# Gated attention stack: splitting the division of a softmax over heads between VectorE and GpSimd, and joining the last stages by block

## The chip, the cores and the metric

The kernel runs on one core of a Trainium2 chip. The metric is the device time of one execution in microseconds; lower is better. The core has five engines with queues of their own: TensorE (PE, matrix products, with a queue PEld for weight loads), VectorE (DVE), ScalarE (ACT), GpSimd (POOL) and SyncE (SP, which issues DMAs). They meet only at semaphores.

## The reference, cut to what matters

Four pairs of a cross attention and a feed-forward layer act on x (2048 tokens, 256 features). The change touches the last attention (L3), whose softmax runs over the 16 heads and not over the keys, and the last feed-forward layer:

```python
# L3 attention: H = 16 heads of 16 features, 1601 keys
scores = einsum('bhqd,bhkd->bhqk', qh, kh) / sqrt(16)
attn = softmax(scores, axis=1)          # over the heads
heads = einsum('bhqk,bhkd->bhqd', attn, vh)
x = x + tanh(g_xattn[3]) * (_merge_heads(heads) @ Wo.T)
# L3 feed-forward, on h = layernorm(x)
scale = maximum(act_scale, 1e-05)
x_int = clip(round(h / scale), -127, 127)
x = x + tanh(g_ffn[3]) * ((x_int * scale) @ (ternary_weight - 1).T + bias)
```

## The kernel before

The program is a row of phases. A phase is a block in which each engine has its own hand-written instruction list; between phases all engines meet at a barrier, and SP clears the phase's semaphores. All is stored with features on partitions, in `xT` (the running sum) and `hT` (work), each 128 partitions x 2 x 2048.

**The loop over heads** (`attention_over_heads`) walks 16 tiles of 128 queries by 13 tiles of keys (12 of 128, one of 65 rows): 208 units. One unit is the 16 score blocks of 128 keys x 128 queries, in two halves of eight heads. For unit u:

- PE computes the scores of a half into one of three PSUM slots (`scores`, L2410). A slot is free again when ACT has taken the exponential of the half that was in it.
- DVE takes the maximum over the 16 heads (`maximum`): one reduction of 2048 elements where the two halves lie in slots side by side (L2480, two units of three), else two of 1024 and a small one (L2485, L2491).
- PE subtracts the maximum from the scores in PSUM with a negated identity (`subtract`, L2421), ACT takes the exponential to SBUF (L2465), POOL adds the 16 heads pairwise in four steps (L2518, L2522).
- DVE inverts the sum (L2497) into a PSUM bank and multiplies all 16 heads by it (`normalise`, L2501, 2048 elements a partition). PE multiplies with the values (`values`, L2433), ACT takes the result out once per query tile (L2455), SP stores it to `hT`.

What sets the order are the lists themselves. DVE's is: maximum(u+2), reciprocal(u), multiplication(u). PE's is: subtract(u), the scores of halves 2u+3 and 2u+4, values(u-3). Scores of half 2u+3 wait for the exponential of unit u's first half, and maximum(u+1) waits for those scores. So from the end of maximum(u) a ring leads over PE, ACT and PE to maximum(u+1), while DVE does a reciprocal and a multiplication.

**The last stages** are separate phases over all four blocks of 512 tokens: the output projection (`out_l3`, in fp32, DVE adds to `xT` at L2534), a layer norm (L232 to L291), the rounding to integers on the whole of `hT` (L2565 to L2575, DVE), the ternary product in fp32 (L373, ACT takes it out at L2577), the gated addition (L1476) and one store of 2 MB (L2636).

Of the kernel before, what the change touches and what calls it, by code (L numbers as in the profile page):

```python
# [2312 lines left out]
def attention_over_heads(nc, C, q_scr, heads_kv, out, later):  # L2313
# [10 lines left out]
    LAG, E_SLOTS = 3, 5  # L2324
    SUM_OPS = 4
    with ExitStack() as held:
# [6 lines left out]
        s_a = tile(nc, held, "sum_a", [P, 2, 8, QW])  # L2333
        o_sb = tile(nc, held, "o_heads", [P, TW])
# [4 lines left out]
        with phase(  # L2339
                nc, "q_in0", "q_in1", "s_psum", "half_max", "max_done", "less_max", "exp_done", "sum_step", "inverted",  # L2340
                "p_done", "pv_done", "o_ready", "stored", "later_in") as (
                block, q_in0, q_in1, s_psum, half_max, max_done, less_max, exp_done, sum_step, inverted,
                p_done, pv_done, o_ready, stored, later_in):
# [55 lines left out]
            def _(pe):  # L2399
# [49 lines left out]
            @block.scalar  # L2449
            def _(act):  # L2450
                def take_out(n):
                    act.wait_ge(pv_done, KT * (n + 1))
# [4 lines left out]
                for u in range(UNITS):
                    kw = rows_of(u)
                    if u % KT == LAG + 1 and u > KT:
                        take_out(u // KT - 1)  # L2460
                    if u >= E_SLOTS:
                        act.wait_ge(pv_done, u - E_SLOTS + 1)
                    for half in range(2):
                        act.wait_ge(less_max, 2 * u + half + 1)
                        act.activation(e_st[0:kw, u % E_SLOTS, HP * half:HP * half + HP, :], half_unit(u, half),  # L2465
                                       ACT.Exp).then_inc(exp_done, 1)
                take_out(Q_TILES - 1)

            @block.vector
            def _(dve):  # L2470
# [22 lines left out]
                def normalise(u):  # L2493
# [17 lines left out]
            def _(pool):  # L2511
                for u in range(UNITS):
# [19 lines left out]
def out_l3(nc, C, w_o):  # L2532
    linear(nc, C.hT, w_o, C.ps, DC,
           lambda eng, bank, m, t: eng.scalar_tensor_tensor(  # L2534
               out=C.xT[:, m, t], in0=bank, scalar=C.gates[:, 3:4], in1=C.xT[:, m, t],
               op0=ALU.mult, op1=ALU.add))


def ffn_l2_and_xattn_l3(nc, C, A, W):
    with ExitStack() as held:  # L2540
        w_o = tile(nc, held, "w_o_last", [P, DC, D])
        with ExitStack() as inner:
            heads_kv = HeadTiles(nc, inner)
            ffn_l2(nc, C, A, W, heads_kv)
            xattn_l3(nc, C, A, W, heads_kv, [(w_o[:, :, :], features(A["L3_xattn_Wo"]))])
        out_l3(nc, C, w_o)


def ffn_l3(nc, C, A, W):

    top = 127.0
    with ExitStack() as held:
        w_i = tile(nc, held, "w_int", [P, DC, D], I32)
        w = tile(nc, held, "w_ternary", [P, DC, D])
        bias = tile(nc, held, "bias", [P, DC])
        y = tile(nc, held, "ffn_out", [P, DC, T])
        scale = tile(nc, held, "act_scale", [P, 2])
        with nc.allow_non_contiguous_dma("bias vector, one feature a partition"):
            layer_norm(nc, C, C.xT, C.hT, loads=[(w_i[:, :, :], features(A["L3_ffn_ternary_weight"])), (bias[:, :], column(A["L3_ffn_bias"])),
                 (scale[:, 0:1], A["L3_ffn_act_scale"].partition_broadcast(P))])  # L2560
        with phase(nc, "step") as (block, step):
            @block.vector
            def _(dve):
                h = C.hT[:, :, :]
                dve.tensor_copy(w[:, :, :], w_i[:, :, :]).then_inc(step, 1)  # L2565
                dve.tensor_scalar(scale[:, 0:1], scale[:, 0:1], 1e-5, None, ALU.max).then_inc(step, 1)
                dve.wait_ge(step, 2)
                dve.tensor_scalar(w[:, :, :], w[:, :, :], 1.0, None, ALU.subtract)
                dve.reciprocal(scale[:, 1:2], scale[:, 0:1]).then_inc(step, 1)
                dve.wait_ge(step, 3)  # L2570
                dve.tensor_scalar(h, h, scale[:, 1:2], top, ALU.mult, ALU.min).then_inc(step, 1)
                dve.wait_ge(step, 4)
                dve.tensor_scalar(h, h, -top, MAGIC, ALU.max, ALU.add).then_inc(step, 1)
                dve.wait_ge(step, 5)
                dve.tensor_scalar(h, h, MAGIC, scale[:, 0:1], ALU.subtract, ALU.mult).then_inc(step, 1)  # L2575
        linear(nc, C.hT, w, C.ps, DC,
               lambda eng, bank, m, t: eng.activation(y[:, m, t], bank, ACT.Identity, bias=bias[:, m:m + 1]),  # L2577
               on_scalar=True)
        add_gated(nc, C, y, 7)
# [43 lines left out]
STAGES = [xattn_l0, ffn_l0, xattn_l1, ffn_l1, xattn_l2, ffn_l2_and_xattn_l3, ffn_l3]  # L2623


def flamingo_kernel(nc, A, out):
    _uses.clear()
    with ExitStack() as held:
# [4 lines left out]
        with phase(nc, "stored") as (block, stored):  # L2633
            @block.sync
            def _(sp):
                sp.dma_start(features(out), C.xT[:, :, :]).then_inc(stored, 16)  # L2636
                sp.wait_ge(stored, 16)
# [14 lines left out]
```

## Time and profile before

| | us |
|---|---|
| median of 3 runs | 5288.85 (5288.84 to 5291.36) |
| the profiled execution | 5289.07, its span 5287.4 |
| the loop over heads, first to last multiplication | 4024.0 to 5196.4 |
| PE busy (share of the span) | 4323.0 (82%) |
| DVE | 3629.5 (69%) |
| ACT | 2183.8 (41%) |
| POOL | 1916.1 (36%) |

The shares are over the whole program, most of which the change leaves alone. The loop over heads takes the fifth from 4000 us on. A share by stretch is read from the rows below. The granted clock is given as a part of 2.4 GHz: 1.00 is 2.4 GHz, 0.50 is 1.2 GHz, and a value between is a mean over a stretch with both.

### The profile page before, as it was taken

The numbers are of one execution on the slowest core, as the hardware profiler recorded it, in microseconds if no ns is written. First come the engines' busy times: TensorE is split into PE (matmuls) and PEld (weight loads), VectorE is DVE, ScalarE is ACT, GpSimd is POOL, SyncE is SP. The second block draws the span as 40 slices with busy tenths as digits, with TensorE's granted clock in tenths as the row PEclk, the third lists the DMA queues.
The fourth block names the chain that finished last, engine by engine and source line by source line (L and its number), as shares of the span: only waits on it lengthen the run. The fifth ranks groups of instructions, "written<-read, shape, count | busy, mean of one in ns | idle before, by whom it ended". The sixth has DMA issues, their size and how long they took to land. (4 is left out here: it accounts for less than half of the span.)

```text
span 5287.4 us, 69100 instructions
## 1 busy us (share of the span) xinstructions
PE 4323.0 (82%) x25928; PEld 1876.0 (35%) x25928; DVE 3629.5 (69%) x5046; ACT 2183.8 (41%) x3346; POOL 1916.1 (36%) x1127
## 2 busy tenths in 40 slices
PE   6899996637899787797999999978996777777775
PEld 2333332213222335442333333334443444444443
DVE  6788885564777221247888888733227999999995
ACT  1677775202466422353555555521113333333331
POOL 0000000110344100003666666620005888888882
PEclk8999998868899898897999999988997777777777
DMA  3111000002100002233020200035001000000000
GB/s 124 35 29 30 14 11 22 0 0 65 37 16 10 20 5 96 85 146 95 21 53 21 52 21 21 9 133 104 0 2 36 9 6 9 9 9 6 9 6 20
DMA packets 192698, 184.67 MB, mean 35 GB/s; under 512 B 67181, under 2 KB 165445, under 8 KB 191756
## 3 DMA queue, kind: packets, MB, share of 16 engines
q1 hardware_dynamic: 188236, 172.24, 12.1%
q10 hardware_dynamic: 4160, 8.39, 0.4%
q8 instruction: 192, 3.15, 0.2%
q14 instruction: 110, 0.90, 0.1%
HBM read 114.09 MB, written 59.87 MB: 33 GB/s over the span
## 5 line engine op out<-in xcount | busy, mean ns | idle before, releaser
L1383 ACT ACTIVATE a2e_st<-ps,fp_cols 128x512 f32<-128x512 f32 (+1 forms) x832 | 529.4, 685 | 470.5 <-PE ps L1237 467.4
L2465 ACT ACTIVATE e_heads<-ps 128x1024 f32<-128x1024 f32 (+1 forms) x416 | 403.0, 1020 | 775.6 <-PE ps L2421 775.6
L1154 POOL TENSOR_TENSOR a2acc<-a2acc,a2e_st 128x1536 f32<-128x1536 f32 (+1 forms) x176 | 619.3, 3519 | 262.4 <-ACT a2e_st L1383 259.2
L2518 POOL TENSOR_TENSOR sum_a<-e_heads 128x1024 f32<-128x1024 f32 (+1 forms) x208 | 488.8, 2350 | 520.5 <-ACT e_heads L2465 519.8
L1016 DVE TENSOR_REDUCE a2mx_part<-ps 128x1 f32<-128x512 f32 (+1 forms) x1024 | 532.7, 565 | 92.4 <-PE ps L998 90.9
L2522 POOL TENSOR_TENSOR sum_a<-sum_a 128x512 f32<-128x512 f32 (+5 forms) x624 | 509.0, 816 | 48.9
L2501 DVE TENSOR_TENSOR e_heads<-e_heads,ps 128x2048 f32<-128x2048 f32 (+1 forms) x208 | 475.6, 2287 | 7.1
L1237 PE MATMUL ps<-a2q_st,a2k_st 128*128 128x512 f16 (+3 forms) x1664 | 472.1, 382 | 4.9 <-PEq L69 4.9
L1016 DVE TENSOR_REDUCE a0mx_part<-ps 128x1 f32<-128x512 f32 (+1 forms) x768 | 401.8, 567 | 89.6 <-PE ps L998 86.4
L2410 PE MATMUL ps<-q_heads,k_heads 96*128 96x128 bf16 (+1 forms) x3328 | 313.1, 253 | 177.9 <-ACT e_heads L2465 163.9
L2421 PE MATMUL ps<-max_top,neg_identb 128*128 128x512 bf16 (+1 forms) x832 | 299.9, 498 | 135.8 <-DVE max_top L2491 91.3
L1265 PE MATMUL ps<-a2e_st,a2v_st 128*64 128x512 f32 (+1 forms) x1664 | 404.6, 607 | 1.2 <-ACT a2e_st L1383 0.8
L998 PE MATMUL ps<-a0k_st,a0q_st 102*128 102x512 bf16 (+1 forms) x1024 | 333.2, 353 | 52.8 <-DMA a0q_st<-with_padding 24.0
L2410 PEld LDWEIGHTS ps<-q_heads,k_heads 96*128 96x128 bf16 (+1 forms) x3328 | 237.2, 115 | 343.6 <-ACT e_heads L2465 314.5
L998 PE MATMUL ps<-a2k_st,a2q_st 128*128 128x512 f16 (+1 forms) x1024 | 326.7, 347 | 25.8 <-DVE a2k_st L1115 14.2
L2480 DVE TENSOR_REDUCE max_top<-ps 128x128 bf16<-128x2048 f32 (+1 forms) x139 | 318.3, 2290 | 25.3 <-PE ps L2410 23.2
L1016 DVE TENSOR_REDUCE a1mx_part<-ps 128x1 f32<-128x512 f32 (+1 forms) x512 | 258.9, 567 | 94.5 <-PE ps L998 93.3
L1383 ACT ACTIVATE a1e_st<-ps,fp_cols 128x512 f32<-128x512 f32 (+1 forms) x416 | 257.7, 686 | 135.0 <-PE ps L1237 133.2
L1237 PE MATMUL ps<-a0q_st,a0k_st 99*128 99x512 bf16 (+1 forms) x832 | 301.6, 387 | 13.7 <-PEq L69 5.1
L1531 POOL PARTITION_ALL_REDUCE q_stat<-q_stat x1 | 0.4, 377 | 836.2 <-DVE q_stat L1520 836.2
L2433 PE MATMUL ps<-e_heads,v_heads 128*32 128x128 f32 x6656 | 292.3, 331 | 6.2 <-DVE e_heads L2501 6.2
L1154 DVE TENSOR_TENSOR a2acc<-a2acc,a2e_st 128x512 f32<-128x512 f32 (+1 forms) x176 | 239.7, 1362 | 79.8 <-ACT a2e_st L1383 79.7
(381 smaller groups left out, 6833.8 us busy)
## 6 DMA issues: line engine op xcount, KB each, us to landing
w<-in_L_ffn_w SPq DMA_DIRECT2D x16, 1024.0 KB, 7.4
a2q_st<-scr_q SPq DMA_DIRECT2D x45, 256.0 KB, 4.8
scr_k<-k_part SPq DMA_DIRECT2D x32, 256.0 KB, 2.4
scr_q<-q_part SPq DMA_DIRECT2D x32, 256.0 KB, 2.4
scr_o<-a2on SPq DMA_DIRECT2D x32, 256.0 KB, 2.3
attended<-scr_o ACTq DMA_DIRECT2D x4, 2048.0 KB, 22.7
a2k_st<-scr_k SPq DMA_DIRECT2D x9, 800.5 KB, 11.7
scr_v<-values SPq DMA_DIRECT2D x26, 256.0 KB, 2.4
```

What stands on the lines that cost most here:

```text
L998: pe.matmul(C.ps[:, SMAX + count % SMAX_N, 0:chunk_cols(c)], q_st[0:max_rows, s % Q_SLOTS, 0, j, d * P:(d + 1) * P], k_st[0:max_rows, s // ...
L1016: last = dve.tensor_reduce(to, src, AX.X, ALU.max)
L1154: eng.tensor_tensor(a, first, e_st[0:kw, t % E_SLOTS, heads_, :], ALU.add).then_inc(mine, 1)
L1237: last = pe.matmul(to, k_st[0:r, s // TB % 2, ch, j, ks], q_st[0:r, s % Q_SLOTS, ch, j, :], start=ch == 0, stop=ch == m_chunk)
L1265: last = pe.matmul(C.ps[64 * (j % 2):64 * (j % 2) + 64, PV + n, :], v[:, j, :], e[:, j, :], **flags)
L1383: last = act.activation(to, src, ACT.Exp, scale=exp_scale[0:kw, :])
L2410: last = pe.matmul(to[:, i, :], k_st[0:R, h, kt * P:kt * P + kw], q_st[0:R, n % 2, h, :], start=i % HG == 0, stop=True, skip_group_check=True)
L2465: act.activation(e_st[0:kw, u % E_SLOTS, HP * half:HP * half + HP, :], half_unit(u, half), ACT.Exp).then_inc(exp_done, 1)
L2480: dve.tensor_reduce(m, all_heads(u), AX.XY, ALU.max).then_inc(max_done, 1)
L2501: dve.tensor_tensor(e, e, r, ALU.mult).then_inc(p_done, 1)
L2518: pool.tensor_tensor(a, e[:, 0:8, :], e[:, 8:16, :], ALU.add).then_inc(sum_step, 1)
L2522: pool.tensor_tensor(a[:, 0:n, :], a[:, 0:n, :], a[:, n:2 * n, :], ALU.add).then_inc(sum_step, 1)
```

## The change

In the loop over heads:

- DVE writes the inverse to SBUF (`r_sb`) instead of PSUM. ACT copies it to the PSUM bank (`copy_inverse`), two units behind its exponentials.
- DVE multiplies 15 heads of unit u-1 (1920 elements) after the reciprocal of unit u. POOL multiplies the sixteenth head of unit u-2 (128 elements) behind the first addition of unit u.
- The exponentials have six slots instead of five, and PE takes the values four units behind instead of three. `values` waits for DVE's and POOL's part.

Behind the loop, projection, layer norm, rounding, ternary product, addition and store are one phase, in which the four blocks follow each other; the weights load during the loop. The ternary product takes bf16 weights and integers; the scale moves into ACT's evacuation, and ACT does the last step of the rounding.

DVE at the end of the loop before (L2480 maximum of the last unit, L2497 reciprocal, L2501 multiplication):

```order
L2480 TENSOR_REDUCE max_top<-ps 65x128
L2497 RECIPROCAL ps<-sum_a 128x128
L2501 TENSOR_TENSOR e_heads<-e_heads,ps 128x2048
L2497 RECIPROCAL ps<-sum_a 128x128
L2501 TENSOR_TENSOR e_heads<-e_heads,ps 128x2048
L2497 RECIPROCAL ps<-sum_a 65x128
L2501 TENSOR_TENSOR e_heads<-e_heads,ps 65x2048
```

The same place now (L2513 reciprocal, L2521 multiplication):

```order
L2493 TENSOR_REDUCE max_top<-ps 65x128
L2513 RECIPROCAL inverse_sb<-sum_a 128x128
L2521 TENSOR_TENSOR e_heads<-e_heads,ps 128x1920
L2513 RECIPROCAL inverse_sb<-sum_a 128x128
L2521 TENSOR_TENSOR e_heads<-e_heads,ps 128x1920
L2513 RECIPROCAL inverse_sb<-sum_a 65x128
L2521 TENSOR_TENSOR e_heads<-e_heads,ps 128x1920
L2521 TENSOR_TENSOR e_heads<-e_heads,ps 65x1920
```

The instructions of a unit keep their places, but the multiplication behind a reciprocal now belongs to the unit before, so the last one (65 rows) has a whole multiplication ahead of it.

POOL before, the last additions of the last unit but one and the whole last unit:

```order
L2522 TENSOR_TENSOR sum_a<-sum_a 128x128
L2518 TENSOR_TENSOR sum_a<-e_heads 65x1024
L2522 TENSOR_TENSOR sum_a<-sum_a 65x512
L2522 TENSOR_TENSOR sum_a<-sum_a 65x256
L2522 TENSOR_TENSOR sum_a<-sum_a 65x128
```

The same place now, to the end of the loop (L2548 and L2554 are the additions, L2540 the sixteenth head):

```order
L2548 TENSOR_TENSOR sum_a<-e_heads 65x1024
L2540 TENSOR_TENSOR e_heads<-e_heads,inverse_sb 128x128
L2554 TENSOR_TENSOR sum_a<-sum_a 65x512
L2554 TENSOR_TENSOR sum_a<-sum_a 65x256
L2554 TENSOR_TENSOR sum_a<-sum_a 65x128
L2540 TENSOR_TENSOR e_heads<-e_heads,inverse_sb 128x128
L2540 TENSOR_TENSOR e_heads<-e_heads,inverse_sb 65x128
```

One instruction of 128 elements has come between the first addition and the other three.

DVE in the last stages before, from the end of the layer norm on:

```order
L277 TENSOR_TENSOR hT<-hT,ps 128x2x512 x2
L67 UNCONDITIONAL_BRANCH
L2562 UNCONDITIONAL_BRANCH
L2565 CAST w_ternary<-w_int 128x512
L2566 TENSOR_SCALAR act_scale<-act_scale 128x1
L2568 TENSOR_SCALAR w_ternary<-w_ternary 128x512
L2569 RECIPROCAL act_scale<-act_scale 128x1
L2571 TENSOR_SCALAR hT<-hT,act_scale 128x4096
L2573 TENSOR_SCALAR hT<-hT 128x4096
L2575 TENSOR_SCALAR hT<-hT,act_scale 128x4096
```

DVE in the last stages now, in the second pass of its list (L2664 adds the projection, L261 to L277 are the layer norm, L2670 and L2672 the rounding, L2677 the final addition):

```order
L261 TENSOR_TENSOR hT<-xT,ps 128x2x512
L269 RECIPROCAL ln_rstd<-ln_std 128x128
L2664 SCALAR_TENSOR_TENSOR xT<-ps,gates,xT 128x2x512
L277 TENSOR_TENSOR hT<-hT,ps 128x2x512
L2670 TENSOR_SCALAR hT<-hT,act_scale 128x2x512
L2672 TENSOR_SCALAR hT<-hT 128x2x512
L2677 SCALAR_TENSOR_TENSOR xT<-ffn_out,gates,xT 128x2x512
```

Before, each of these lines ran through all four blocks in a phase of its own.

The diff, cut:

```diff
-    LAG, E_SLOTS = 3, 5
+    LAG, E_SLOTS = 4, 6
+    MOST = heads - 1
+        r_sb = tile(nc, held, "inverse_sb", [P, 2, QW])
             def inverse(u):
-                at = (u % 2) * QW
-                return C.ps[0:rows_of(u), RB, at:at + QW]
+                return C.ps[0:rows_of(u), RB, 0:QW]
# PE, values(u)
-                    pe.wait_ge(p_done, u + 1)
+                    pe.wait_ge(most_done, u + 1)
+                    pe.wait_ge(rest_done, u + 1)
# ACT
+                def copy_inverse(u):
+                    kw = rows_of(u)
+                    act.wait_ge(inverted, u + 1)
+                    if u:
+                        act.wait_ge(most_done, u)
+                    act.activation(inverse(u), r_sb[0:kw, u % 2, :], ACT.Copy).then_inc(copied, 1)
...
+                    if u >= 2:
+                        copy_inverse(u - 2)
# DVE
-                    dve.reciprocal(inverse(u), s_a[0:kw, u % 2, 0, :]).then_inc(inverted, 1)
-                    dve.wait_ge(inverted, u + 1)
-                    e = e_st[0:kw, u % E_SLOTS]
-                    r = inverse(u).rearrange("p (a q) -> p a q", a=1).to_broadcast([kw, heads, QW])
-                    dve.tensor_tensor(e, e, r, ALU.mult).then_inc(p_done, 1)
+                    if u >= 2:
+                        dve.wait_ge(copied, u - 1)
+                        dve.wait_ge(rest_done, u - 1)
+                    dve.reciprocal(r_sb[0:kw, u % 2, :], s_a[0:kw, u % 2, 0, :]).then_inc(inverted, 1)
+                def scale_most(u):
+                    dve.wait_ge(copied, u + 1)
+                    e = e_st[0:kw, u % E_SLOTS, 0:MOST, :]
+                    r = inverse(u).rearrange("p (a q) -> p a q", a=1).to_broadcast([kw, MOST, QW])
+                    dve.tensor_tensor(e, e, r, ALU.mult).then_inc(most_done, 1)
...
-                    normalise(u)
+                    invert(u)
+                    if u:
+                        scale_most(u - 1)
+                scale_most(UNITS - 1)
# POOL
+                def scale_rest(u):
+                    pool.wait_ge(inverted, u + 1)
+                    e = e_st[0:kw, u % E_SLOTS, MOST:heads, :]
+                    r = r_sb[0:kw, u % 2, :].rearrange("p (a q) -> p a q", a=1).to_broadcast([kw, heads - MOST, QW])
+                    pool.tensor_tensor(e, e, r, ALU.mult).then_inc(rest_done, 1)
# last stages: PE's list (project, mean, ternary: one block each)
+                project(0)
+                project(1)
+                mean(0)
+                for b in range(TB):
+                    if b + 1 < TB:
+                        mean(b + 1)
+                    N.variance(pe, C, sems, b)
+                    if b + 2 < TB:
+                        project(b + 2)
+                    N.spread_out(pe, C, sems, b)
+                    if b:
+                        ternary(b - 1)
+                ternary(TB - 1)
# last stages: DVE
+                def quantise(b):
+                    h = C.hT[:, :, N.cols(b)]
+                    dve.wait_ge(scaled, b + 1)
+                    dve.tensor_scalar(h, h, L.scale[:, 1:2], top, ALU.mult, ALU.min).then_inc(limited, 1)
+                    dve.wait_ge(limited, b + 1)
+                    dve.tensor_scalar(h, h, -top, MAGIC, ALU.max, ALU.add).then_inc(shifted_up, 1)
# last stages: ACT's list (round_off writes bf16 integers, take_out the product)
+                N.square(act, sems, 0)
+                for b in range(TB):
+                    if b + 1 < TB:
+                        N.square(act, sems, b + 1)
+                    N.root(act, C, sems, b)
+                    if b:
+                        round_off(b - 1)
+                        take_out(b - 1)
+                round_off(TB - 1)
+                take_out(TB - 1)
# last stages: SP
+                for b in range(TB):
+                    sp.wait_ge(x_final, b + 1)
+                    sp.dma_start(features(out)[:, :, N.cols(b)], C.xT[:, :, N.cols(b)]).then_inc(stored, 16)
```

`project(b)` waits for the addition of block b-1, since it reuses two PSUM banks.

## Rows read from the trace of the kernel before

**Rows 1.** Busy time by stretch (us, engines, TensorE clock, DMA share, GB/s).

```profile
4300.00:4500.00 200.00, 150.78 (x1822) 90.00 (x1823) 195.87 (x130) 69.28 (x73) 168.57 (x142) 0.78 0.04 8
...
5198.00:5287.00 89.00, 48.42 (x208) 23.21 (x208) 32.12 (x30) 12.84 (x18) 0.00 (x0) 0.79 0.08 29
```

**Rows 2.** One line of the program: the multiplication L2501.

```profile
L2501 DVE TENSOR_TENSOR e_heads<-e_heads,ps x208: 2282/2286/2289, 4024.0 to 5196.4; 128x2048 f32<-128x2048 f32 x96, 65x2048 f32<-65x2048 f32 x8
```

**Rows 3.** Timeline of three units in the loop over heads (start, us, work, [idle before]).

```profile
4425.40 1.89 PE L2421 MATMUL ps<-max_top,neg_identb 128*128 128x512 bf16 x4 [0.31 <-DVE max_top L2491]
...
4427.61 1.95 PE L2410 MATMUL ps<-q_heads,k_heads 96*128 96x128 bf16 x16 [0.32 <-ACT e_heads L2465]
...
4428.68 2.29 DVE L2480 TENSOR_REDUCE max_top<-ps 128x128 bf16<-128x2048 f32 x1
...
4431.36 1.42 PE L2421 MATMUL ps<-max_top,neg_identb 128*128 128x512 bf16 x4
...
4434.18 2.29 DVE L2480 TENSOR_REDUCE max_top<-ps 128x128 bf16<-128x2048 f32 x1
...
4434.45 2.35 POOL L2518 TENSOR_TENSOR sum_a<-e_heads 128x1024 f32<-128x1024 f32 x1 [0.89 <-ACT e_heads L2465]
...
4436.38 0.95 DVE L2497 RECIPROCAL ps<-sum_a 128x128 f32<-128x128 f32 x1
...
4436.53 1.04 PE L2421 MATMUL ps<-max_top,neg_identb 128*128 128x512 bf16 x4 [0.46 <-DVE max_top L2480]
4436.88 2.61 POOL L2522 TENSOR_TENSOR sum_a<-sum_a 128x512 f32<-128x512 f32 x3
...
4437.37 2.29 DVE L2501 TENSOR_TENSOR e_heads<-e_heads,ps 128x2048 f32<-128x2048 f32 x1
...
4439.45 2.35 POOL L2518 TENSOR_TENSOR sum_a<-e_heads 128x1024 f32<-128x1024 f32 x1
4439.57 2.35 DVE L2485 TENSOR_REDUCE max_half<-ps 128x128 bf16<-128x1024 f32 x2
...
4442.29 0.95 DVE L2497 RECIPROCAL ps<-sum_a 128x128 f32<-128x128 f32 x1
...
4442.43 1.04 PE L2421 MATMUL ps<-max_top,neg_identb 128*128 128x512 bf16 x2 [1.57 <-DVE max_top L2491]
```

**Rows 4.** Busy time by stretch, two stretches inside those units and behind.

```profile
4422.40:4432.00 9.60, 8.96 (x94) 5.58 (x93) 9.35 (x9) 1.94 (x2) 7.99 (x6) 0.50 0.01 2
4432.40:4442.20 9.80, 5.93 (x102) 3.76 (x100) 9.72 (x7) 3.88 (x4) 8.52 (x8) 1.00 0.00 0
```

**Rows 5.** Groups by line and shape, 4000 to 5209 us.

```profile
L2522 POOL TENSOR_TENSOR sum_a<-sum_a 128x512 f32<-128x512 f32 x192 | 242.9, 1265 | 15.1
...
L2522 POOL TENSOR_TENSOR sum_a<-sum_a 128x128 f32<-128x128 f32 x192 | 87.3, 455 | 15.0
```

**Rows 6.** Timeline of the end of the loop and the last projection.

```profile
5195.42 0.96 DVE L2497 RECIPROCAL ps<-sum_a 65x128 f32<-65x128 f32 x1 [1.65 <-POOL sum_a L2522]
...
5209.48 16.13 PE L373 MATMUL ps<-hT,w_o_last 128*128 x32 [8.79 <-DVEq L378]
...
5215.46 0.75 DVE L2534 SCALAR_TENSOR_TENSOR xT<-ps,gates,xT 128x512 f32 x1 [1.31 <-PE ps L373]
```

**Rows 7.** Groups by line and shape, 5209 us to the end.

```profile
L261 DVE TENSOR_TENSOR hT<-xT,ps 128x1024 f32<-128x1024 f32 x4 | 4.8, 1191 | 3.2 <-PE ps L232 3.2
...
L1476 DVE SCALAR_TENSOR_TENSOR xT<-ffn_out,gates,xT 128x2048 f32<-128x2048 f32 x2 | 4.6, 2347 | 18.6 <-PEq L69 18.6
...
L2571 DVE TENSOR_SCALAR hT<-hT,act_scale 128x4096 f32<-128x4096 f32 x1 | 2.4, 2353 | 0.0
...
L291 ACT ACTIVATE ln_std<-ps,eps 128x128 f32<-128x128 f32 x4 | 1.4, 358 | 0.5 <-PE ps L244 0.5
```

**Rows 8.** Timeline: the last store.

```profile
5280.22 0.39 SPq L2636 DMA_DIRECT2D out_xT<-xT  x1
```

**Rows 9.** Waits of the DMA queue, 5190 to 5287 us (total, times, longest).

```profile
SPq L67 <- DMA out_xT<-xT: 6.0, 1, 6.0
```

More of the change, by code:

```diff
@@ L2529, in xattn_l3, with __init__, loads, last_stages @@
     attention_over_heads(nc, C, W["q256"], heads_kv, C.hT, later)
[L2532 to L2539, printed above, removed]
+class LastWeights:
+    def __init__(self, nc, held):
+        self.w_o = tile(nc, held, "w_o_last", [P, DC, D])
+        self.w_int = tile(nc, held, "w_int", [P, DC, D], I32)
+        self.bias = tile(nc, held, "bias_last", [P, DC])
+        self.scale = tile(nc, held, "act_scale", [P, 2])
+    def loads(self, A):
+        return [(self.w_o[:, :, :], features(A["L3_xattn_Wo"])), (self.w_int[:, :, :], features(A["L3_ffn_ternary_weight"])),
+                (self.bias[:, :], column(A["L3_ffn_bias"])),
+                (self.scale[:, 0:1], A["L3_ffn_act_scale"].partition_broadcast(P))]
+def last_stages(nc, C, A, W, out):
     with ExitStack() as held:
-        w_o = tile(nc, held, "w_o_last", [P, DC, D])
+        L = LastWeights(nc, held)
         with ExitStack() as inner:
@@ L2562, in _ @@
             @block.vector
             def _(dve):
[L2564 to L2578, printed above, removed]
@@ new lines, in finish @@
+                def finish(b):
+                    x = C.xT[:, :, N.cols(b)]
+                    dve.wait_ge(y_ready, b + 1)
+                    dve.scalar_tensor_tensor(out=x, in0=y[:, b % 2], scalar=C.gates[:, 7:8], in1=x,
+                                             op0=ALU.mult, op1=ALU.add).then_inc(x_final, 1)
+                dve.memset(magic[:, :], -MAGIC)
+                dve.tensor_scalar(w[:, :, :], L.w_int[:, :, :], 1, None, ALU.subtract)
+                dve.tensor_scalar(L.scale[:, 0:1], L.scale[:, 0:1], 1e-5, None, ALU.max).then_inc(prepared, 1)
@@ new lines, in _ @@
+                dve.wait_ge(prepared, 1)
+                dve.reciprocal(L.scale[:, 1:2], L.scale[:, 0:1]).then_inc(prepared, 1)
+                dve.wait_ge(prepared, 2)
+                add(0)
+                add(1)
+                N.center(dve, C, sems, 0)
+                for b in range(TB):
+                    if b + 1 < TB:
+                        N.center(dve, C, sems, b + 1)
+                    N.invert(dve, sems, b)
+                    if b + 2 < TB:
+                        add(b + 2)
+                    N.scale(dve, C, sems, b)
+                    quantise(b)
+                    if b:
+                        finish(b - 1)
@@ new lines, in _, with round_off, take_out @@
+                finish(TB - 1)
+            @block.scalar
+            def _(act):
+                def round_off(b):
+                    act.wait_ge(shifted_up, b + 1)
+                    if b >= 2:
+                        act.wait_ge(product_ready, b - 1)
+                    act.activation(ints[:, b % 2], C.hT[:, :, N.cols(b)], ACT.Identity, bias=magic[:, :]).then_inc(ints_ready, 1)
+                def take_out(b):
+                    act.wait_ge(product_ready, b + 1)
+                    if b >= 2:
+                        act.wait_ge(x_final, b - 1)
+                    for m in range(DC):
+                        last = act.activation(y[:, b % 2, m, :], C.bank(PRODUCT + m), ACT.Identity, scale=L.scale[:, 0:1],
+                                              bias=L.bias[:, m:m + 1])
+                    last.then_inc(y_ready, 1)
+                N.square(act, sems, 0)
+                act.wait_ge(prepared, 2)
+                for b in range(TB):
+                    if b + 1 < TB:
+                        N.square(act, sems, b + 1)
+                    N.root(act, C, sems, b)
+                    if b:
+                        round_off(b - 1)
+                        take_out(b - 1)
+                round_off(TB - 1)
+                take_out(TB - 1)
@@ L2632, in flamingo_kernel @@
             stage(nc, C, A, W)
[L2633 to L2637, printed above, removed]
+        last_stages(nc, C, A, W, out)
 def kernel(**inputs):
```

73 lines of the change are left out of this document (56 added, 17 removed).

## The prediction

> **What bounds the kernel now.** I first read the busy time by stretch [rows 1]: in the loop over heads DVE is busy for 195.9 of 200 us, POOL for 168.6, PE for 150.8, at a mean granted clock of 0.78. DVE sets the pace, but POOL is not far behind. The line of the multiplication gives the pace: 208 units, the first at 4024.0, the last at 5196.4, so 1172.4/207 = 5.664 us a unit [rows 2].
>
> The timeline shows what such a unit consists of [rows 3]. On DVE, from start to start: the one-piece maximum 2.20 (4434.18 to 4436.38), reciprocal 0.99 (to 4437.37), multiplication 2.20 (to 4439.57); in each third unit the maximum in two halves takes 2.72 (4439.57 to 4442.29). So DVE alone would need 5.39 for two units of three and 5.91 for the third, 5.56 on average. The missing 0.10 is a wait ahead of a maximum. It is seen where PE stands at half clock: subtraction to subtraction is 4425.40 to 4431.36, 5.96 us without a pause but one of 0.32, while in the part at full clock PE has gaps of 0.46 and 1.57. The clock rows belong to these stretches: 0.50 with PE busy 8.96 of 9.60, and 1.00 with 5.93 of 9.80 [rows 4]. The mean of 0.78 means that PE stands at 1.2 GHz for 44% of the time. In these parts PE, not DVE, sets the end of a unit.
>
> The three units of the timeline take 17.03 us (4425.40 to 4442.43).
>
> **The loop, part by part.**
>
> DVE, elements: 1920 instead of 2048. Between 1024 elements (1191 ns, a line of the layer norm with one operand in PSUM too [rows 7]) and 2048 (2286 [rows 2]) an element costs 1.07 ns, so 128 fewer save 0.14 us.
>
> DVE, dependence: the reciprocal was followed 0.99 us later by a multiplication that waited for it, 0.04 more than its 0.95. A DVE instruction that waits for nothing starts 0.08 to 0.09 before the end of the one ahead: multiplication 2.29, the next 2.20 later; maximum 2.29, the next 2.20 later [rows 3]. The multiplication now uses an older inverse, so 0.12 more is saved. Its inverse was copied by ACT almost a unit earlier, and the copy (0.36, the nearest row is an activation of 128x128 from PSUM [rows 7]) lies in ACT's idle time: ACT is busy for 69 of 200 us [rows 1]. The copy waits for a multiplication that ends before the next maximum, hence before ACT's next exponential can be due. Bounds for 0.12: 0, and 0.12.
>
> The Trainium skill (VectorE: DVE Perf Modes, The DRAIN you can't avoid) says that a semaphore between chained VectorE instructions costs nothing extra; by it only the 0.14 would be saved. This trace disagrees: +0.04 with the wait, -0.08 without.
>
> DVE alone so comes to 2.20+0.87+2.06 = 5.13 and 2.72+0.87+2.06 = 5.65, on average 5.30.
>
> POOL: without a wait one unit follows the other after 5.00 us (4434.45+2.35+0.08 is 4436.88; 4436.88+2.61-0.04 is 4439.45; 2.43+2.57 = 5.00 [rows 3]). The sixteenth head is one more instruction of 128 elements, of which the addition takes 0.455 [rows 5]. It waits for nothing late, and separates two dependent instructions whose gap of 0.08 goes. So 5.00+0.455-0.04-0.04-0.08 = 5.30. With the gap kept it is 5.50. No row shows POOL's multiplication; bounds are 0.455 and that of four times the elements, 1.265 [rows 5]; I take the first, its row has the same shape.
>
> PE: nothing is added. At half clock a unit stays 5.96. Laid through the three units of rows 3, with the same clock: subtraction at 0 (4425.40), the next maximum can start at 3.28 as before, since PE leads to it, the next subtraction at 5.96 by PE, the maximum after it at 8.78 (4434.18). From there DVE leads at full clock: 5.13 instead of 5.39, so the next at 13.92, and the closing subtraction at 16.78 instead of 17.03. That is 5.59 a unit. The other way: at half clock 44% of the time 5.96 a unit, else 5.30, gives 1/(0.44/5.96+0.56/5.30) = 5.57; the same formula gives 5.73 for before, 0.07 more than measured, so it is rather 5.50. I take 5.55, between. Ends: 5.30 (PE never in the way) and 5.66 (no gain).
>
> Saved: (5.664-5.55) x 208 = 24 us; ends 76 and 0.
>
> **The ends of the loop.** Before, the last reciprocal started at 5195.42, and one multiplication followed [rows 6]. Now the multiplication of the unit before lies between (2.15), then the copy (0.36 and a handoff of 0.1), and POOL's last sum comes 0.46 later; 0.14 is saved on the last multiplication. Cost 2.9, with the query tiles' change (ACT's evacuation behind one more copy) 3. If that delays the values at each of 15 tiles by the copy's 0.36, it is 8.
>
> **The last stages.** Before: from the first projection at 5209.48 to the end of the span at 5287.4, 77.9 us [rows 6]. In it DVE is busy for 32, PE for 48 of the 89 us [rows 1]; the rest are engines that wait for a whole phase. Now, block by block, from the first matmul:
>
> First projection 6.0 (5209.48 to 5215.46, at half clock [rows 6]); addition 1.3 (between 1191 ns for 1024 elements and half of 2347, with its fixed part [rows 7]); project(1) waits for it, 3.4 at full clock (24 of the 32 instructions end in the 10.2 us up to 5225.61 [rows 6]); mean 1.9; centring 1.2; square, variance and handoffs 1.9; project(2) 3.4: 19.1. Behind it DVE has left: six additions of 1.28 = 7.7, four scalings and two centrings of 1.19 = 7.1, eight roundings of 0.7 (a quarter of 2353 with a fixed part) = 5.6, three reciprocals of 0.95 = 2.9, together 23.3. Laying the three lists beside each other I find 8.5 of waits in it, most for the last two blocks' ternary product and evacuation, which nothing covers. That makes 51. PE is mostly idle there, so I expect half clock in part: 4.5 more (from bounds of 0, and of 9 if all small products double). Then issue and last store: the 2 MB store landed 6.0 us after its wait began [rows 9], 7.2 after 5280.22 [rows 8] to the end of the span; a quarter of it is estimated at 3.5 (ends 2 and 6). 51+4.5+3.5 = 59, so 19 saved; ends 12 (waits twice as long) and 26. The final product goes from fp32 to bf16, which removes about three quarters of its PE time; it is in the 51.
>
> **Sum.** -24+3-19 = -40. The sum is against the profiled execution, 5289.07 (span 5287.4); the median of the runs is 5288.85, 0.2 less. So 5249.
>
> **Rivals.**
>
> *PE gets out of the way* (20%). DVE and POOL come to 5.30 both. If the shorter units keep PE denser and so at full clock for longer, the loop approaches 5.38 (half clock for 15% of the time in the same formula): 59 saved, -59+3-19 = -75, 5214. For it: at full clock PE's gaps were 0.46 and 1.57 and shrink by 0.26 [rows 3]. Against: in the first half of rows 4 PE was 93% busy and stayed at half clock for nearly 10 us.
>
> *The loop keeps its pace* (15%). The half-clock parts shift until PE leads in all units, at 5.66. Then -16: 5273. For it: two of the three steps of the ring above did not move at all.
>
> *The wait costs nothing* (4%). Then DVE alone needs 5.42 and the formula above gives 5.65, less the same 0.07 5.58, and the ends of the PE part keep it near 5.60: 13 saved, with the ends -29: 5260. It is the page's rule above: by the Trainium skill (VectorE: DVE Perf Modes) this is the case, and the rows of the wait speak against it.
>
> *POOL becomes the bound* (5%), the other side. All of DVE's list waits for POOL's sums, once a unit. If the multiplication by a repeated operand takes POOL as long as an addition of 512 elements, a unit is 5.30+0.81 = 6.11 us: 93 lost in the loop, +77 in all, 5366. It decides from 0.455+0.36 = 0.82 us for the instruction on in the loop; in the whole from 0.89 (the 16 us saved elsewhere are 0.08 a unit), and from 0.95 it is slower by over 0.2%. For it: POOL has idle time of only 31 in 200 us [rows 1]. Against: addition and multiplication of one shape should differ little, and DVE's reciprocal in SBUF has one input only.
>
> *The last stages don't get shorter* would cost 19 and leave 5268; it is inside the range.
>
> **How the numbers follow.** 55% for the forecast, 20, 15, 4 and 5% for the rivals, 1% for others. A measurement of this kernel tells about 0.2%, 10.6 us, from no change. All but the rival on POOL, and a small part of the third (a loop at 5.66 with a poor end), are faster by more: 0.92 faster, 0.04 the same, 0.04 slower. The range runs from the first rival's edge, 5214, to the second's, 5274.
>
> **What would show it.** Per unit: L2521 at 2.15 and starting 0.87 after L2513; L2540 at 0.46; the first and last multiplication 5.55 x 207 = 1149 us apart; waits of the maximum L2493 for PE grown to over 0.2 a unit; the ends of the clock levels as before. Wrong would be: L2513 waiting for POOL in most units, a copy L2464 that DVE waits for, a mean clock under 0.7. In the last stages: from the first projection to the end 59 us, no phase between, the last store short. If the loop's pace is over 5.66, the prediction is wrong in its main step.

## The result, and the profile after

The changed kernel takes 5201.74 us (median of 5 runs, 5195.83 to 5204.86), the kernel before beside it 5289.79 (5288.84 to 5293.39): 88 us less, ratio 0.9826 with a 95% interval of 0.9815 to 0.9837. The forecast was 5249, with a range of 5214 to 5274. The direction was right; the gain is 2.2 times the forecast, and the time lies outside the range.

In the profiled execution after the change the span is 5201.6 us, and this line of its page has the busy time of each engine.

```profile
PE 4206.5 (81%) x25898; PEld 1821.2 (35%) x25912; DVE 3561.7 (68%) x5049; ACT 2244.6 (43%) x3558; POOL 1990.6 (38%) x1335
```

By stretch (as [rows 1]: length, PE, PEld, DVE, ACT and POOL busy, granted clock, DMA):

```profile
4300.00:4500.00 200.00, 139.93 (x1972) 86.88 (x1968) 198.13 (x139) 85.24 (x117) 193.32 (x189) 0.91 0.04 9
5125.00:5201.00 76.00, 43.92 (x242) 21.64 (x236) 34.90 (x35) 17.46 (x23) 1.99 (x4) 0.70 0.08 30
```

In the loop POOL is now busy for 193.3 of 200 us, which is all but its handoffs, and the mean granted clock rose from 0.78 to 0.91, so PE is at 1.2 GHz for 18% of this stretch instead of 44% (over the 188 units used below: 18% instead of 42%). The multiplication, as [rows 2]:

```profile
L2521 DVE TENSOR_TENSOR e_heads<-e_heads,ps x208: 2087/2094/2149, 4034.8 to 5129.6; 128x1920 f32<-128x1920 f32 x96, 65x1920 f32<-65x1920 f32 x8
```

The 188 units between the 13th and the 201st multiplication take 5.304 us each, against 5.684 in the same units before; this figure is called the pace below. (The 5.664 of the prediction included the end of the loop, where the maxima are over.) Three units, as [rows 3]:

```profile
4423.31 0.94 DVE L2513 RECIPROCAL inverse_sb<-sum_a 128x128 f32<-128x128 f32 x1
...
4423.45 1.04 PE L2422 MATMUL ps<-max_top,neg_identb 128*128 128x512 bf16 x4 [1.24 <-DVE max_top L2504]
...
4424.17 2.10 DVE L2521 TENSOR_TENSOR e_heads<-e_heads,ps 128x1920 f32<-128x1920 f32 x1
...
4426.18 2.27 DVE L2493 TENSOR_REDUCE max_top<-ps 65x128 bf16<-65x2048 f32 x1
...
4426.93 2.36 POOL L2548 TENSOR_TENSOR sum_a<-e_heads 128x1024 f32<-128x1024 f32 x1
4428.37 0.94 DVE L2513 RECIPROCAL inverse_sb<-sum_a 128x128 f32<-128x128 f32 x1
...
4429.23 2.09 DVE L2521 TENSOR_TENSOR e_heads<-e_heads,ps 128x1920 f32<-128x1920 f32 x1
4429.24 0.47 POOL L2540 TENSOR_TENSOR e_heads<-e_heads,inverse_sb 128x128 f32<-128x128 f32 x1
4429.65 2.62 POOL L2554 TENSOR_TENSOR sum_a<-sum_a 128x512 f32<-128x512 f32 x3
...
4431.24 2.27 DVE L2493 TENSOR_REDUCE max_top<-ps 128x128 bf16<-128x2048 f32 x1
...
4432.23 2.35 POOL L2548 TENSOR_TENSOR sum_a<-e_heads 65x1024 f32<-65x1024 f32 x1
```

DVE: reciprocal to multiplication 0.86 (4423.31 to 4424.17; before 0.99), multiplication to maximum 2.01 (before 2.20), maximum to reciprocal 2.19. POOL: its long addition starts at 4426.93 and at 4432.23, 5.30 apart, and there is no pause in between. PE, at full clock, has a gap of 1.24 ahead of the subtraction where there was one of 1.57.

From the profiled executions, to the first projection and from it:

| | before | after | difference |
|---|---|---|---|
| start of the loop's first scores | 4008.4 | 4013.7 | +5.3 |
| loop, to the first projection (5209.48, 5142.32) | 1201.1 | 1128.6 | -72.5 |
| last stages | 77.9 | 59.3 | -18.6 |
| span | 5287.4 | 5201.6 | -85.8 |

The first line is not the change's: over all kernels of this study, whose code up to there is the same, the scores began between 4007 and 4016 us.

The end of the loop and the last stages, as [rows 6 to 8] (start, us, work, idle before), and the last store's wait, as [rows 9]:

```profile
5126.24 0.95 DVE L2513 RECIPROCAL inverse_sb<-sum_a 65x128 f32<-65x128 f32 x1 [2.32 <-POOL sum_a L2554]
5127.11 2.09 DVE L2521 TENSOR_TENSOR e_heads<-e_heads,ps 128x1920 f32<-128x1920 f32 x1
...
5129.60 2.15 DVE L2521 TENSOR_TENSOR e_heads<-e_heads,ps 65x1920 f32<-65x1920 f32 x1 [0.40 <-ACT ps L2464]
...
5142.32 5.89 PE L2627 MATMUL ps<-hT,w_o_last 128*128 128x512 f32 x8 [8.58 <-PEq L69]
...
5178.23 2.08 PE L254 MATMUL ps<-ln_rstd,pick_block 128*128 128x128 f32 x8 [4.43 <-DVE ln_rstd L269]
...
5195.49 1.28 DVE L2677 SCALAR_TENSOR_TENSOR xT<-ffn_out,gates,xT 128x1024 f32<-128x1024 f32 x1 [3.18 <-ACT ffn_out L2714]
```

```profile
SPq L67 <- DMA out_xT<-xT: 2.4, 1, 2.4
```

Two multiplications now stand behind the last reciprocal, with the wait for ACT's copy between; the last stages take 59.3 us from 5142.32, with PE at half clock at the end (2.08 for the eight matmuls that took 1.16 at full clock) and a last store that lands 2.4 us after its wait began.

### The profile page after: what moved, and what is told of

Its sections match the earlier page's. It is cut to its first block and busy times, and to the rows that moved or that the text cites. A ratio compares the mean times of both kernels' runs of the same rounds, so it can differ in the third digit from the quotient of the medians.

```text
span 5201.6 us, 69890 instructions
## 1 busy us (share of the span) xinstructions
PE 4206.5 (81%) x25898; PEld 1821.2 (35%) x25912; DVE 3561.7 (68%) x5049; ACT 2244.6 (43%) x3558; POOL 1990.6 (38%) x1335
## 5 line engine op out<-in xcount | busy, mean ns | idle before, releaser
L2548 POOL TENSOR_TENSOR sum_a<-e_heads 128x1024 f32<-128x1024 f32 (+1 forms) x208 | 489.2, 2352 | 385.3 <-ACT e_heads L2474 385.1
L2554 POOL TENSOR_TENSOR sum_a<-sum_a 128x512 f32<-128x512 f32 (+5 forms) x624 | 510.9, 819 | 32.8
L2411 PE MATMUL ps<-q_heads,k_heads 96*128 96x128 bf16 (+1 forms) x3328 | 286.1, 237 | 213.0 <-ACT e_heads L2474 198.7
L2521 DVE TENSOR_TENSOR e_heads<-e_heads,ps 128x1920 f32<-128x1920 f32 (+1 forms) x208 | 435.6, 2094 | 0.4 <-ACT ps L2464 0.4
L2422 PE MATMUL ps<-max_top,neg_identb 128*128 128x512 bf16 (+1 forms) x832 | 239.9, 415 | 137.8 <-DVE max_top L2493 71.9
L2411 PEld LDWEIGHTS ps<-q_heads,k_heads 96*128 96x128 bf16 (+1 forms) x3328 | 212.2, 107 | 357.9 <-ACT e_heads L2474 332.5
L1385 ACT ACTIVATE a0e_st<-ps,pad_col 128x512 f32<-128x512 f32 x384 | 240.2, 687 | 94.8 <-PE ps L1237 93.3
```

What stands on the lines that cost most here:

```text
L2411: last = pe.matmul(to[:, i, :], k_st[0:R, h, kt * P:kt * P + kw], q_st[0:R, n % 2, h, :], start=i % HG == 0, stop=True, skip_group_check=True)
L2521: dve.tensor_tensor(e, e, r, ALU.mult).then_inc(most_done, 1)
```

## The experiments

All times are in us. Pace is a unit's time from the 13th to the 201st multiplication; "DVE alone" is a unit's time where DVE waits for nobody, from the spacings without a wait; the clock is the mean over the same units. What a pace has over "DVE alone" is DVE's waits. The interval is the 95% interval of the ratio to the kernel before, run beside each kernel.

| kernel | median us | ratio, interval | pace | DVE alone | clock |
|---|---|---|---|---|---|
| before | 5289.8 to 5292.1 | | 5.684 | 5.56 | 0.79 |
| e1 | 5274.5 | 0.9968 (0.9955-0.9980) | 5.689 | 5.56 | 0.79 |
| e8 | 5271.5 | 0.9961 (0.9947-0.9975) | 5.670 | 5.56 | 0.80 |
| e7 | 5269.9 | 0.9958 (0.9944-0.9972) | 5.654 | 5.55 | 0.81 |
| e6 | 5255.5 | 0.9937 (0.9921-0.9954) | 5.601 | 5.56 | 0.91 |
| e5 | 5249.2 | 0.9924 (0.9908-0.9941) | 5.570 | 5.11 | 0.86 |
| e3 | 5238.1 | 0.9899 (0.9883-0.9916) | 5.499 | 5.42 | 0.87 |
| e4 | 5229.8 | 0.9883 (0.9867-0.9900) | 5.451 | 5.37 | 0.88 |
| e10 | 5231.5 | 0.9884 (0.9869-0.9899) | 5.454 | 5.37 | 0.93 |
| e2 | 5220.3 | 0.9870 (0.9853-0.9886) | 5.308 | 5.24 | 0.91 |
| e9 | 5209.2 | 0.9844 (0.9831-0.9858) | 5.341 | 5.24 | 0.93 |
| e11 | 5205.5 | 0.9836 (0.9823-0.9850) | 5.337 | 5.26 | 0.95 |
| e12 | 5205.3 | 0.9837 (0.9824-0.9851) | 5.313 | 5.24 | 0.91 |
| after | 5201.7 | 0.9826 (0.9815-0.9837) | 5.304 | 5.24 | 0.91 |

**e1: only the last stages are new.** `attention_over_heads` is put back whole.

> The loop over heads is that of the kernel before, the last stages are those of the changed kernel. Theory A (the two parts add, and each is worth what the two traces show: 72.5 us in the loop, 18.6 behind it): about 5271, the loop at 5.68 us a unit and a mean clock of 0.79. Rival (the two profiled executions also differ by 5.3 us ahead of the loop, in phases with the same code; if that comes with the new last stages, for example by other addresses): about 5276.

Measured: 5274.5, ratio 0.9968, 17 us; the last stages take 59.5 us in its trace (5211.42 to 5270.9). Both theories lie in the interval, and the scores began at 4009.7: the 5.3 us do not come with the new stages.

**e2: only the loop is new.**

> The loop over heads is that of the changed kernel, the last stages are those of before. Theory A (the parts add): about 5217 to 5222, 5.30 us a unit, mean clock 0.91. Rival (part of the gain in the loop belongs to the other last stages, such as their loads during the loop): over 5230.

Measured: 5220.3, 5.308 a unit, clock 0.91; by the ratio that is 69 us. With e1's 17 that is 86, what e12 gives for both. The parts add.

**e3: only the order.** Against the changed kernel:

```diff
-                    dve.reciprocal(r_sb[0:kw, u % 2, :], s_a[0:kw, u % 2, 0, :]).then_inc(inverted, 1)
+                    dve.reciprocal(inverse(u), s_a[0:kw, u % 2, 0, :]).then_inc(inverted, 1)
-                    e = e_st[0:kw, u % E_SLOTS, 0:MOST, :]
+                    e = e_st[0:kw, u % E_SLOTS]
```

with `inverse(u)` as before, no `copy_inverse` and no `scale_rest`.

> Changed kernel, but DVE multiplies all 16 heads and writes the inverse to PSUM itself, in two places by turns as before; only the order is the new one (the multiplication one unit behind, values four units behind, six slots). DVE alone needs 2.20+0.87+2.20 = 5.27 and 5.79 in each third unit, 5.44 on average. Theory A (a shorter unit on DVE keeps TensorE denser, the half clock gets rarer, and the wait for PE goes with it): 5.45 to 5.50 a unit, mean clock 0.85 or more, about 5230. Theory B (each part gives what it takes off DVE, the wait for PE of about 0.12 a unit stays): 5.56 a unit, clock 0.79, about 5245. For the multiplication, which took 2287 ns for 2048 elements before and 2094 for 1920 after, 60 ns less than elements explain: if this comes from the wait on the instruction just ahead, it is 2227 here; if it comes from who writes the inverse to PSUM, it stays 2287.

Measured: 5238.1, 5.499 a unit, clock 0.87; by stretch:

```profile
4300.00:4500.00 200.00, 140.55 (x1876) 85.37 (x1876) 197.45 (x135) 72.02 (x76) 174.61 (x147) 0.87 0.03 7
4900.00:5100.00 200.00, 142.66 (x1888) 87.51 (x1880) 197.22 (x135) 71.66 (x76) 174.51 (x147) 0.86 0.03 7
```

The clock goes up although no element was taken off DVE: theory A, at the upper end of its pace, with a time 8 us over its "about 5230". The order, with the slots and the distance that it needs, is worth 0.185 a unit, half of the whole; against e8, which has these slots and this distance, it is 0.17. Of it 0.14 is DVE alone (5.56 to 5.42) and the rest waits for PE. The multiplication takes 2272 ns: the wait is 15 of the 60 ns, the rest is not the order's.

**e4: the copy too, but all heads on DVE.** `MOST = heads`, no `scale_rest`.

> Changed kernel, but DVE multiplies all 16 heads and POOL none; the inverse goes over SBUF and ACT's copy as in the changed kernel. DVE alone: 5.24+0.13 = 5.37 a unit, POOL 5.00. Theory A: 5.38 to 5.42 a unit, mean clock about 0.88, 5218 to 5226. Theory B (wait for PE of 0.1 a unit comes back when DVE is slower): 5.48, 5240. If POOL, not DVE, binds the changed kernel, this one must show DVE busy for over 99% between the ends of the loop, and POOL waiting in each unit.

Measured: 5229.8, 5.451, clock 0.88. It lies between the two theories. The sign that was named for POOL as the bound came out short: DVE is busy for 98.7% of the 188 units, not over 99%, and POOL waits for ACT in 149 of them, not in each. The multiplication takes 2227 ns, 45 less than in e3, with the inverse written to PSUM by ACT instead of DVE; 0.048 a unit. The head on POOL is then worth 5.451-5.304 = 0.147, against 0.14 by its elements.

**e5: two heads on POOL.** `MOST = heads - 2`.

> Changed kernel, but POOL multiplies two of the 16 heads and DVE 14. DVE alone then needs 5.24-0.13 = 5.11 a unit. POOL: 5.00+0.73-0.16 = 5.57. Theory A (POOL already binds the changed kernel, at 5.30, and sets the pace by its own sum): 5.57 to 5.60 a unit, about 5255 to 5260, DVE waiting for POOL's sums in nearly every unit. Rival (DVE and PE bind, POOL has slack): 5.20 to 5.30, at most 5200.

Measured: 5249.2 (6 us under theory A's time) and 5.570 a unit: POOL's own sum, which was worked out as 5.57. POOL never waits, and DVE's reciprocal waits for POOL's sum in 168 of 188 units. DVE was relieved, and the kernel got 44 us slower than e12. The list of waits of over 0.05 us (total, times, longest, 4300 to 5000 us) has what the changed kernel's does not:

```profile
DVE inverse_sb L2513 <- POOL sum_a L2554: 30.8, 64, 0.6
```

**e6: matmuls without effect in the loop of before.**

```diff
                         values(u - LAG)
+                        if u + 1 < UNITS and (u - LAG) % KT != KT - 1:
+                            for _ in range(4 if together(u + 1) else 12):
+                                pe.matmul(C.ps[:, PVB, 0:QW], C.identb[:, :], zeros[:, :],
+                                          start=False, stop=False, skip_group_check=True)
```

> The loop of the kernel before, with the last stages of the changed one, and matmuls without effect (a product of zeros, 128 columns each) behind the values: 12 ahead of a maximum in two halves, 4 ahead of the others, none in the last unit of a query tile. They take PE 0.7 and 0.2 us at full clock, in gaps of 1.57 and 0.46, and delay nothing there. Theory A (PE's gaps at full clock are what brings the half clock, and the half clock costs DVE 0.12 a unit): the mean clock rises from 0.79 to 0.90 or more and the pace falls from 5.684 to 5.57 to 5.60, 5252 to 5260. Rival (the clock does not depend on these gaps): clock 0.79, the fillers cost PE up to 1.3 us more in a unit at half clock, 5.75 or more, over 5285.

Measured: 5255.5, 19 us under e1, which differs in the fillers alone, and 16 us under e8, which differs in the slots too but ran beside it; 5.601 a unit. By stretch:

```profile
4300.00:4500.00 200.00, 147.34 (x2089) 95.09 (x2087) 197.32 (x132) 69.97 (x74) 171.51 (x144) 0.91 0.03 8
4900.00:5100.00 200.00, 147.51 (x2084) 95.14 (x2082) 197.26 (x133) 69.62 (x74) 171.35 (x142) 0.91 0.03 7
```

and in the timeline, the fillers (L2452) between the values and the end of a maximum:

```profile
4436.20 1.08 PE L2435 MATMUL ps<-e_heads,v_heads 128*32 128x128 f32 x32
...
4437.22 0.84 PE L2452 MATMUL ps<-zeros,identb 128*128 128x128 bf16 x12
...
4438.09 0.95 DVE L2503 RECIPROCAL ps<-sum_a 128x128 f32<-128x128 f32 x1
```

DVE's own work is untouched, 5.56 a unit. More work on PE made the kernel faster, because PE then stood at full clock for 82% of the time instead of 58%: the wait for PE fell from 0.12 to 0.04 a unit. This is the direct test of the cause: the half clock that the fillers took away had cost the kernel before some 0.08 us a unit, 17 us.

**e7: the changed kernel, slowed on DVE.**

```diff
+                        if u > 1:
+                            dve.wait_ge(padded, u - 1)
+                        dve.reciprocal(pad[:, 0, 0:PAD], C.mean_w[:, 0:PAD]).then_inc(padded, 1)
```

> Changed kernel with one reciprocal of 49 elements more on DVE in each unit, 0.38 us from start to start, so that DVE alone needs 5.62 a unit, near the kernel before, while all else stays new. Theory A (the clock follows the pace): mean clock back to 0.80, a wait for PE ahead of the maxima again, 5.67 to 5.72 a unit, 5278 to 5288. Rival (the new order itself keeps the clock up): clock 0.90, 5.62 a unit, about 5268.

Measured: 5269.9, 5.654 a unit. By stretch:

```profile
4300.00:4500.00 200.00, 142.80 (x1864) 88.01 (x1868) 198.91 (x167) 79.43 (x111) 183.37 (x179) 0.84 0.03 7
4900.00:5100.00 200.00, 151.38 (x1826) 90.40 (x1825) 197.97 (x164) 77.89 (x110) 181.22 (x176) 0.78 0.03 7
```

and a unit in which DVE waits for nobody:

```profile
4104.48 2.10 DVE L2523 TENSOR_TENSOR e_heads<-e_heads,ps 128x1920 f32<-128x1920 f32 x1
4106.49 0.45 DVE L2535 RECIPROCAL pad<-mean_w 128x49 f32<-128x49 f32 x1
4106.86 2.23 DVE L2495 TENSOR_REDUCE max_top<-ps 128x128 bf16<-128x2048 f32 x1
4109.00 0.94 DVE L2515 RECIPROCAL inverse_sb<-sum_a 128x128 f32<-128x128 f32 x1
4109.86 2.09 DVE L2523 TENSOR_TENSOR e_heads<-e_heads,ps 128x1920 f32<-128x1920 f32 x1
```

The clock went back to 0.81 over the loop: it follows the pace and not the new order. So the rival falls by its clock, although the time is close to the rival's and under theory A's. The reason is the padding: it takes 0.37 from start to start, but the maximum behind it takes 0.06 less than elsewhere (2.23 instead of 2.29), so the unit above has 5.38, and DVE alone 5.55, not 5.62. The wait for PE is then 0.10 a unit, near the 0.12 of the kernel before at nearly the same clock.

**e8: only slots and distance.** `LAG, E_SLOTS = 4, 6` in the loop of before.

> The loop of the kernel before with the last stages of the changed one, and of the loop's changes only the six slots and the values four units behind. Theory A (they only make room for the later multiplication): 5.68 to 5.69 a unit, as with the loop of before, 5270 to 5276. Rival (values further behind free PE at the tile ends or take the PE lead away): 5.65 or less, 5266 or less.

Measured: 5271.5, 5.670 a unit, between theory and rival: no difference from e1 that the intervals show.

**e9: the fillers in the changed kernel.**

> Changed kernel with the matmuls without effect of e6 in PE's gaps. Theory A (POOL, which runs without a pause at 5.295 us a unit, binds the changed kernel): the mean clock rises to 0.95 or more, the pace stays at 5.29 to 5.30, the time within 0.1% of the changed kernel. Rival (DVE with its remaining waits for PE binds): 5.25 a unit, 11 us less.

Measured: 5209.2, the clock at 0.93, 5.341 a unit; 4 us more than e12, with overlapping intervals. The rival (11 us less) falls, but the pace did not stay at POOL's 5.30 either: POOL's first addition now waits for ACT 18 times, and DVE's waits for PE grew to 15.8 us over the 188 units, from 8.7 in the changed kernel (10.4 in e12).

**e10: the fillers with all heads on DVE.**

> e4 (all 16 heads on DVE) with the same filling matmuls. There POOL has slack, and the pace of 5.451 is DVE's own 5.37 and a wait for PE of 0.08. Theory A (the wait belongs to the half clock): clock 0.95, 5.37 to 5.40 a unit, 5214 to 5220. Rival (the wait is PE's chain at any clock, or the fillers cost as much as they bring): 5.45, 5230.

Measured: 5231.5, 5.454: nothing gained on e4, theory A fails here. The timeline at a query tile's start shows why (DVE and PE):

```profile
4823.94 0.94 DVE L2517 RECIPROCAL inverse_sb<-sum_a 128x128 f32<-128x128 f32 x1
...
4824.21 1.46 PE L2453 MATMUL ps<-zeros,identb 128*128 128x128 bf16 x12
...
4825.46 1.80 PE L2424 MATMUL ps<-max_top,neg_identb 128*128 128x512 bf16 x4
...
4828.36 2.29 DVE L2498 TENSOR_REDUCE max_top<-ps 128x128 bf16<-128x2048 f32 x1 [1.33 <-PE ps L2413]
```

PE is at half clock here; the twelve fillers (L2453) take 1.46 instead of 0.84 and push the subtraction 1.4 us behind the maximum (4824.02), and the next maximum waits 1.33. Over the 188 units the maxima wait for PE 24 times, 13.0 us in all, against 37 times and 11.2 us in e4: the fillers remove short waits and add long ones. In e6 the same sum is 5.1 us, against 13.1 in the kernel before. So a higher clock alone buys nothing where the fillers stand in the way of the subtraction.

**e11: a balance of both engines.** Fillers, POOL's head on DVE in each sixth unit, and project(1) in the banks of the ternary product.

> A version meant to beat both: changed kernel with the filling matmuls, POOL's head given back to DVE in each sixth unit (POOL 5.21, DVE 5.26 on average), and the projection of block 1 in the two banks of the ternary product, so that it need not wait for the addition of block 0 (1.4 us). If POOL binds the changed kernel and the fillers take the PE wait away: 5.27 a unit, 6 us in the loop and 1.4 behind it, 0.15% less than the changed kernel. Rival (handoffs between the two engines in uneven units cost it again): within 0.05%, or slower.

Measured: 5205.5 against 5205.3 for e12: the rival, and no version of this study beats the changed kernel. But the sum hides two parts. The loop takes 5.337 a unit against e12's 5.313, 5 us more, and from the first projection to the end it takes 56.1 us, where the eleven traces with the changed kernel's own last stages have 58.9 to 59.8. The projection in other banks seems worth about 3 us; with the changed kernel's loop it was not tried.

**e12: the changed kernel again.**

> The changed kernel again, on the same chip as the other three, as their measure: 5196 to 5205, POOL's period 5.295, clock 0.91. Rival for the reading of its pace: if the period of POOL differs here from its own sum of 5.29 to 5.30, POOL does not bind.

Measured: 5205.3, 5.313 a unit, clock 0.91; its best run was 5201.1. POOL's first additions are 5.309 apart on average, 0.01 over its own sum, because nine of the 188 units are longer than the others. By the rival's words POOL is then not the whole bound.

## Why the prediction was wrong

**The step that failed** is the last term of the loop, "I take 5.55, between". It added to DVE's own 5.30 a share of half-clock units, and held that share at 44%, as [rows 1] had it before the change. Both ways to that term, the three units laid out and the formula, kept the clock of before. With the measured 18% and the measured 5.24 for DVE alone the same formula gives 1/(0.18/5.96+0.82/5.24) = 5.36, less its 0.07 5.29, where 5.30 was measured. The share is no constant of the kernel: with nothing added to PE the table's pace and clock fall in line, 5.68 at 0.79, 5.67 at 0.80, 5.65 at 0.81, 5.57 at 0.86, 5.50 at 0.87, 5.45 at 0.88, 5.30 at 0.91. e7 shows that the pace moves the clock, e6 that the clock moves the wait. PE does the same work in less time and its gaps at full clock shrink, and the half clock gets rarer: over the 188 units the trace before has 59 stretches at half clock, 7.7 us long on average, the trace after 37 of 4.8 us. With it goes a part of the wait for PE: 105 waits of the maxima, 13.1 us, became 27 waits, 8.7 us. That is the first rival, which had 20%; what was held against it, that PE was 93% busy at half clock for 10 us, was one stretch of the kernel before, and neither their number nor their length stayed. Its own figure of 5.38 was still too long, since the 0.07 by which the formula overstates was not taken off: with it, 5.31 a unit and some 5199 for the kernel.

By size: DVE was forecast at 5.30 and the loop at 5.55; the 0.25 for PE was 0.06 to 0.07 in truth. That is 0.19 x 208 = 40 us of the 51 by which the loop came out shorter than forecast (72.5 saved, with its end, against 24-3); the other 11 or 12 are DVE's own 0.06, below. The part ahead of the loop, 5.3 us longer in the profiled execution, hides some of it in the sum.

**DVE, elements and dependence.** 0.14 and 0.12 were forecast, DVE alone from 5.56 to 5.30; it came to 5.24. The dependence is borne out: 0.12 at the reciprocal (the multiplication started 0.03 behind its end, now 0.08 before it), and e3 has 0.14 on DVE alone from the order. The statement of the Trainium skill (VectorE: DVE Perf Modes, The DRAIN you can't avoid), that such a semaphore costs nothing extra, doesn't hold in this loop, by the same 0.03 and -0.08. The missing 0.06 is in the multiplication: 2094 ns where 2150 were expected. e3 and e4 divide it: 15 ns with the wait, 45 with the change of the engine that writes the inverse to PSUM.

**POOL.** Forecast 5.30, measured 5.295 where it makes no pause. The sixteenth head takes 457 ns, the addition of its shape had 455 [rows 5]:

```profile
L2548 POOL TENSOR_TENSOR sum_a<-e_heads 128x1024 f32<-128x1024 f32 x192 | 451.6, 2352 | 385.3 <-ACT e_heads L2474 385.1
...
L2540 POOL TENSOR_TENSOR e_heads<-e_heads,inverse_sb 128x128 f32<-128x128 f32 x192 | 87.8, 457 | 0.0
```

The idle time of 385.3 is that ahead of the loop. Is POOL the bound of the changed kernel? Its first additions are 5.28 to 5.31 apart in 180 of the 188 units (mean of all 5.307), and it waits for ACT in only 6. DVE's reciprocal trails that addition by 5.4 to 7.9 us, least towards the end of the loop, where DVE waits 1.7 and 2.3 us for POOL's last two sums. DVE falls behind where PE is at half clock and catches up at full clock. But within the 188 units it waits for POOL 3 times, 0.24 us in all, so its pace is its own 5.24 and its waits for PE, also 5.30. The two engines are tied to about 0.01 a unit. e5 shows that a longer list on POOL sets the pace. That a shorter one, or fewer waits for PE, would gain nothing is not shown: in e9 and e11, made to test it, the waits for PE grew to 15.8 and 12.0 us, from 8.7.

**The wait for PE** did not grow to over 0.2 a unit, as expected of the new kernel; it halved, and stands in few places. This is one of the two largest (PE's values, PE's subtraction, DVE's maximum):

```profile
4728.46 1.94 PE L2435 MATMUL ps<-e_heads,v_heads 65*32 65x128 f32 x32
...
4730.33 1.89 PE L2422 MATMUL ps<-max_top,neg_identb 128*128 128x512 bf16 x4
...
4733.62 2.29 DVE L2493 TENSOR_REDUCE max_top<-ps 128x128 bf16<-128x2048 f32 x1 [0.93 <-PE ps L2411]
```

At half clock PE comes from the values 0.5 us late to the subtraction (the maximum had ended at 4729.81), and the next maximum waits 0.93. Of the 12 such waits over 0.4 us behind the first multiplication, 10 follow the multiplication of the second or third unit of a query tile. "POOL becomes the bound" was nearly right as a place and wrong as a price, since its instruction costs 0.46; "the loop keeps its pace" fell.

**The ends.** Two multiplications behind the last reciprocal, as laid out: from 5126.24 to the last multiplication at 5129.60 are 3.4, where it was 1.0 (5195.42, and the reciprocal's 0.96): 2.4 more, against the 2.9 forecast. The last stages: 59 forecast, 59.3 measured, -18.6 against -19; of the 59, 55.5 were to the end of the last addition and 3.5 behind it, and 54.5 (5142.32 to 5195.49+1.28) and 4.8 were measured. That step was right in size; that it fits to 0.3 us is luck, since two errors of about 1 us cancel and the 4.5 for half clock was a guess between 0 and 9.

## What to carry to other kernels

Where a loop's bound changes hands between an engine and TensorE at half clock, the share of half clock can't be taken over from before the change: here a shorter unit (e3, the changed kernel) brought more than its own saving, and a unit slowed on VectorE (e7) paid it back. Move an instruction that waits for the one ahead of it on VectorE one unit further before taking elements off it: here the order was worth 0.17 to 0.185 us a unit, a head less 0.147. When a share of work goes to a second engine, add up its whole list with the handoffs: one head fitted GpSimd to within 0.06 us of VectorE, two made the kernel 44 us slower.

## What the runs showed of the hardware

- Matmuls of zeros in TensorE's gaps raised the mean granted clock from 0.79 to 0.91 in the kernel before and made it 16 us faster (e6 against e8); at half clock each costs twice as much, and in the faster loops they brought nothing (0.91 to 0.93 in e9, 0.88 to 0.93 in e10).
- VectorE's multiplication of 128x2048 with an operand in PSUM took 2287 ns behind the reciprocal that wrote it (before), 2272 one unit later (e3), and 2227 where ScalarE had written it (e4). Whether the writer or the place in the bank counts was not tried.
- ScalarE's copy of 128x128 from SBUF to PSUM took 282 ns in the changed kernel; the prediction had taken 358 for it, from the root of the same shape.
- In these loops GpSimd started an instruction 0.04 to 0.06 us before the end of the one ahead if it didn't wait for it, and 0.08 after it if it did; VectorE 0.08 before and 0.03 after.
